# New positions for the steps of all four engines in an attention and mixture-of-experts kernel

## The edit

Only the four tables differ. No step is added or dropped, no instruction has another shape, and the engine that does a step stays. Most of the some 390 lines of the tables differ in a number; these are the lines of VectorE and TensorE for the last six sums and the output, and those for the first stage. A step that has no line keeps its default: `CB` 11, 12 and 13 are at 89.7, 93.7 and 97.7, `HL` 45 at 78.6, `L2` 53, 54 and 55 at 85.5, 86.5 and 87.5; `OA` had 87.55 and TensorE's `OT` keeps 87.6.

```diff
 TENSOR_MOVED
...
+    ('NMT', 0): -0.848,
     ('MX', 1, 0, 0): -0.846,
...
     ('MX', 1, 1, 0): -0.844,
-    ('NMT', 0): -0.842,
...
-    ('L1', 53): 73.0729,
...
-    ('L2', 44): 77.3812,
...
+    ('L1', 53): 76.3922,
+    ('L1', 54): 77.425,
+    ('L1', 55): 77.4688,
+    ('L2', 44): 77.5126,
     ('L2', 45): 77.5563,
     ('L2', 46): 77.575,
-    ('L1', 54): 77.6352,
     ('L2', 47): 77.6954,
-    ('L1', 55): 77.8157,
-    ('OT', 1): 88.5}
...
+    ('OA',): 86.0,
+    ('OT', 1): 88.5,
+    ('OB', 2): 89.0,
+    ('OB', 3): 89.2}
...
 VECTOR_MOVED
...
+    ('CB', 7): 77.299,
+    ('HID', 43): 78.0058,
+    ('CB', 8): 78.1456,
+    ('HL', 41): 78.213,
     ('HID', 47): 78.2804,
-    ('CB', 8): 83.521,
-    ('CB', 9): 86.5222,
-    ('HID', 51): 86.6377,
-    ('HL', 49): 86.6954,
-    ('CB', 10): 86.9659,
-    ('HL', 53): 87.2364,
-    ('HID', 55): 88.4682,
+    ('CB', 9): 78.4402,
+    ('HL', 49): 80.2198,
+    ('HID', 51): 81.0298,
+    ('CB', 10): 84.1331,
+    ('HID', 55): 85.6848,
+    ('HL', 53): 87.6924,
+    ('OT',): 120.85,
+    ('OB', 2): 144.0,
+    ('OB', 3): 144.5,
     ('OT', 1): 144.5}
```

More of the change, by code:

```diff
@@ L154 @@
     ('KS', 2, 0, 256): -0.9157,
-    ('MX', 0, 1, 0): -0.9028,
-    ('MX', 0, 2, 0): -0.89,
+    ('MX', 0, 1, 0): -0.9064,
+    ('MX', 0, 2, 0): -0.8904,
     ('MX', 0, 3, 0): -0.8837,
+    ('NMT', 0): -0.848,
     ('MX', 1, 0, 0): -0.846,
+    ('KS', 3, 0, 256): -0.845,
+    ('ST', 0, 0, 0): -0.8445,
     ('MX', 1, 1, 0): -0.844,
-    ('NMT', 0): -0.842,
[L161 to L167, removed]
+    ('ST', 0, 1, 0): 1.2542,
+    ('QS', 2, 0, 256): 1.4739,
+    ('MX', 1, 2, 0): 1.6071,
     ('MX', 1, 3, 0): 1.7023,
+    ('YT', 1): 1.7404,
+    ('ST', 0, 2, 0): 1.785,
+    ('ST', 0, 3, 0): 1.8296,
+    ('MX', 2, 0, 0): 1.8742,
     ('KP', 1): 2.0521,
-    ('ST', 0, 3, 0): 2.474,
-    ('MX', 2, 0, 0): 2.7279,
     ('NMT', 1): 3.5299,
-    ('QP', 1): 3.8312,
+    ('QP', 1): 3.9193,
+    ('MX', 2, 1, 0): 4.0995,
+    ('ST', 1, 0, 0): 4.2797,
     ('VP', 0): 4.4793,
[L175 to L178, removed]
+    ('MX', 2, 2, 0): 4.7225,
+    ('ST', 1, 1, 0): 4.9657,
+    ('KS', 0, 256, 256): 5.1296,
     ('QS', 0, 256, 256): 5.1296,
     ('QS', 3, 0, 256): 5.1296,
-    ('ST', 1, 1, 0): 5.1296,
     ('ST', 1, 2, 0): 5.1297,
-    ('ST', 1, 3, 0): 6.5594,
+    ('ST', 1, 3, 0): 6.0486,
     ('MX', 2, 3, 0): 6.5797,
     ('PV', 0, 1): 7.05,
+    ('NMT', 2): 7.1281,
     ('MX', 3, 0, 0): 7.2063,
[L187 to L190, removed]
+    ('MX', 3, 1, 0): 8.2308,
+    ('VP', 1): 8.256,
     ('ST', 2, 0, 0): 8.2812,
-    ('ST', 2, 1, 0): 8.2916,
-    ('MX', 3, 2, 0): 8.3019,
     ('MX', 3, 3, 0): 8.427,
-    ('NT', 0): 9.3983,
+    ('KS', 1, 256, 256): 9.1214,
+    ('ST', 2, 1, 0): 9.3463,
+    ('NT', 0): 9.5712,
+    ('MX', 3, 2, 0): 9.6289,
     ('ST', 2, 2, 0): 9.9272,
@@ L199 @@
     ('MX', 4, 0, 0): 11.5146,
-    ('ST', 2, 3, 0): 11.5198,
-    ('MX', 4, 0, 1): 11.7978,
+    ('MX', 4, 0, 1): 11.5172,
     ('NMT', 3): 12.0757,
-    ('KS', 2, 256, 256): 12.3511,
-    ('MX', 4, 1, 0): 13.0233,
+    ('ST', 2, 3, 0): 12.7864,
+    ('MX', 4, 1, 0): 12.8456,
+    ('KS', 2, 256, 256): 12.9048,
     ('MX', 4, 1, 1): 13.6954,
[L206 to L213, removed]
+    ('ST', 3, 0, 0): 13.8946,
+    ('MX', 4, 2, 0): 13.9943,
+    ('QS', 1, 256, 256): 14.0939,
+    ('ST', 3, 1, 0): 14.0992,
+    ('MX', 4, 2, 1): 14.1427,
+    ('ST', 3, 2, 0): 14.2691,
+    ('QS', 2, 256, 256): 14.3132,
+    ('MX', 4, 3, 0): 14.3572,
     ('MX', 4, 3, 1): 14.5296,
@@ L217 @@
     ('MX', 5, 0, 0): 14.5429,
[L218 to L229, removed]
-    ('MX', 5, 3, 0): 16.8172,
[L231 to L237, removed]
-    ('PV', 3, 0): 18.5558,
[L239 to L245, removed]
-    ('ST', 5, 0, 0): 20.2468,
[L247 to L255, removed]
+    ('MX', 5, 0, 1): 14.5994,
+    ('ST', 3, 3, 0): 14.6559,
+    ('MX', 5, 1, 0): 15.5681,
+    ('NMT', 4): 15.5912,
+    ('MX', 5, 1, 1): 15.6143,
+    ('B1T',): 15.7067,
+    ('ST', 4, 0, 0): 15.8132,
+    ('MX', 5, 2, 0): 15.8534,
+    ('ST', 4, 0, 1): 15.8936,
+    ('MX', 5, 2, 1): 16.2935,
+    ('KS', 3, 256, 256): 16.6131,
+    ('MX', 5, 3, 0): 16.8172,
+    ('ST', 4, 1, 0): 16.8342,
+    ('QS', 3, 256, 256): 16.9407,
+    ('MX', 5, 3, 1): 17.0472,
+    ('ST', 4, 1, 1): 17.4227,
+    ('NT', 1): 17.7981,
+    ('MX', 6, 0, 0): 18.4957,
+    ('ST', 4, 2, 0): 18.5546,
+    ('PV', 3, 0): 18.5558,
+    ('PV', 3, 1): 18.5558,
+    ('ST', 4, 2, 1): 18.5877,
+    ('ST', 4, 3, 0): 18.6234,
+    ('MX', 6, 0, 1): 18.7323,
+    ('NMT', 5): 18.8411,
+    ('MX', 6, 1, 0): 19.0589,
+    ('ST', 4, 3, 1): 19.0684,
+    ('NT', 2): 20.1457,
+    ('MX', 6, 1, 1): 20.1962,
+    ('ST', 5, 0, 0): 20.2468,
+    ('MX', 6, 2, 0): 20.7903,
+    ('MX', 6, 2, 1): 21.1551,
+    ('ST', 5, 0, 1): 21.2422,
+    ('NT', 3): 21.2857,
+    ('ST', 5, 1, 0): 21.3292,
+    ('MX', 6, 3, 0): 21.6773,
+    ('ST', 5, 1, 1): 21.7383,
+    ('MX', 6, 3, 1): 22.0106,
     ('MX', 7, 0, 0): 22.2828,
@@ L259 @@
     ('PV', 4, 1): 22.4658,
[L260 to L265, removed]
+    ('ST', 5, 2, 1): 22.5828,
+    ('MX', 7, 0, 1): 22.612,
+    ('NMT', 6): 22.784,
+    ('AT', 0): 22.9267,
+    ('ST', 5, 3, 0): 23.0694,
+    ('MX', 7, 1, 0): 23.212,
     ('MX', 7, 1, 1): 23.2637,
+    ('ST', 5, 3, 1): 23.3164,
+    ('PV', 4, 2): 23.3559,
     ('PV', 4, 3): 23.6852,
[L268 to L276, removed]
-    ('ST', 6, 1, 0): 26.2732,
[L278 to L281, removed]
+    ('MX', 7, 2, 0): 23.727,
+    ('ST', 6, 0, 0): 23.7479,
+    ('MX', 7, 2, 1): 23.7689,
+    ('ST', 6, 0, 1): 24.5189,
+    ('WO', 0): 24.7869,
+    ('MX', 7, 3, 0): 24.9209,
+    ('ST', 6, 1, 0): 26.2732,
+    ('MX', 7, 3, 1): 26.361,
+    ('ST', 6, 1, 1): 26.4489,
+    ('PV', 5, 0): 26.4707,
+    ('NT', 4): 26.4925,
+    ('ST', 6, 2, 0): 26.5566,
     ('ST', 6, 2, 1): 26.5663,
     ('PV', 5, 1): 26.8235,
+    ('NMT', 7): 26.8852,
     ('ST', 6, 3, 0): 26.9469,
-    ('NMT', 7): 27.7972,
     ('X2T', 0): 27.9984,
     ('PV', 5, 2): 28.05,
-    ('PV', 5, 3): 28.2,
-    ('ST', 6, 3, 1): 28.5276,
+    ('PV', 5, 3): 28.0875,
+    ('ST', 6, 3, 1): 28.125,
     ('ST', 7, 0, 0): 28.9578,
     ('GT', 0): 29.0421,
+    ('NT', 5): 29.0843,
     ('L1', 0): 29.1264,
[L293 to L296, removed]
+    ('ST', 7, 0, 1): 29.8459,
+    ('L1', 1): 29.8498,
+    ('ST', 7, 1, 0): 29.8596,
     ('L1', 2): 29.8694,
-    ('ST', 7, 1, 1): 30.011,
-    ('L1', 3): 30.0417,
+    ('ST', 7, 1, 1): 30.2259,
+    ('L1', 3): 30.318,
     ('ST', 7, 2, 0): 30.4102,
@@ L303 @@
     ('PV', 6, 2): 30.8318,
+    ('PV', 6, 3): 30.8477,
     ('ST', 7, 2, 1): 30.8636,
[L305 to L308, removed]
+    ('ST', 7, 3, 0): 30.8931,
+    ('L1', 4): 30.9225,
     ('L1', 5): 31.88,
-    ('NT', 6): 31.907,
-    ('L1', 6): 31.968,
+    ('ST', 7, 3, 1): 31.8867,
+    ('MKT', 0): 31.8901,
+    ('NT', 6): 31.9383,
+    ('L1', 6): 31.9684,
     ('PV', 7, 0): 31.9985,
-    ('MKT', 0): 32.115,
     ('PV', 7, 1): 32.1175,
@@ L317 @@
     ('L1', 8): 32.1864,
[L318 to L326, removed]
[L327 to L336 removed]
+    ('L1', 9): 32.2375,
@@ L337 @@
+    ('NT', 7): 32.2887,
+    ('L1', 10): 34.2004,
+    ('L2', 0): 34.4952,
+    ('L1', 11): 34.7899,
+    ('AT', 1): 34.8397,
+    ('L2', 1): 35.0541,
+    ('L1', 12): 35.2685,
+    ('L2', 2): 35.3428,
+    ('WO', 1): 35.4172,
+    ('L1', 13): 35.5765,
+    ('L2', 3): 35.6113,
+    ('L2', 4): 35.6461,
+    ('L2', 5): 35.7156,
+    ('L1', 14): 36.4519,
+    ('L1', 15): 36.6258,
+    ('L2', 6): 36.6266,
+    ('L1', 16): 36.6275,
+    ('L1', 17): 37.4737,
     ('X2T', 1): 37.7218,
     ('L2', 7): 37.9552,
-    ('L1', 18): 38.9785,
@@ L340 @@
-    ('L2', 8): 40.0018,
-    ('GT', 1): 40.0463,
-    ('L2', 9): 40.0908,
+    ('L1', 18): 38.211,
+    ('L2', 8): 38.4668,
+    ('GT', 1): 39.2454,
+    ('L2', 9): 41.0785,
     ('L2', 10): 41.4077,
-    ('L1', 19): 42.6355,
+    ('L1', 19): 42.1304,
     ('L2', 11): 42.8531,
[L346 to L354, removed]
@@ L395 @@
-    ('L1', 45): 66.3774,
-    ('L1', 46): 68.4194,
-    ('L2', 35): 69.0024,
+    ('L2', 12): 42.868,
+    ('L1', 20): 42.883,
+    ('L2', 13): 42.8905,
+    ('L1', 21): 42.898,
+    ('L1', 22): 45.5211,
+    ('L1', 23): 46.2944,
+    ('MKT', 1): 46.562,
+    ('L2', 14): 46.8296,
+    ('L2', 15): 47.3648,
+    ('L1', 24): 47.4535,
+    ('L2', 16): 47.4634,
+    ('L2', 17): 47.4733,
+    ('L1', 25): 47.4995,
+    ('L1', 26): 48.0542,
+    ('L1', 27): 48.3316,
+    ('L2', 18): 48.609,
+    ('L1', 28): 50.8925,
@@ new lines @@
+    ('L1', 29): 51.2053,
+    ('L2', 19): 51.5181,
+    ('L2', 20): 51.8308,
+    ('L1', 30): 52.0186,
+    ('L2', 21): 52.2064,
+    ('L1', 31): 52.5978,
+    ('L2', 22): 52.9892,
+    ('L1', 32): 55.5829,
+    ('L2', 23): 56.5164,
+    ('L1', 33): 57.4499,
+    ('L1', 34): 57.766,
+    ('L2', 24): 57.8713,
+    ('L1', 35): 58.0427,
+    ('L2', 25): 58.2142,
+    ('L2', 26): 58.3858,
+    ('L1', 36): 58.5575,
+    ('L1', 37): 60.1399,
+    ('L2', 27): 60.3333,
+    ('L2', 28): 60.43,
```

(202 more changed lines are left out.)

264 lines of the change are left out of this document (107 added, 157 removed).

## The program it belongs to

```python
x = x + attn_block(layernorm(x))     # layernorm again inside, 16 heads of 8, causal softmax, wo, residual
xn = layernorm(x)
gate = xn @ W_gate                   # 8 experts, the top 2 are kept
mask = softmax(where(gate >= kth, gate, -inf))
h = relu(xn @ W1[e] + b1[e])         # for every expert e, 128 -> 512
y = h @ W2[e] + b2[e]                # 512 -> 128
out = x + xn + mean_over_e(y * mask)
```

## Where the time went without the edit

| | |
|---|---|
| time, median of 3 | 119.25 us |
| profiled execution | 119.14 us |
| its span, slowest core | 117.4 us |
| spans of the 8 cores | 115.9 to 117.4 us |
| busy share PE, PEld, DVE, ACT, POOL | 92%, 79%, 81%, 66%, 75% |
| share of PE in the chain that ended last | 76% |
| share of DVE in that chain | 12% |

### Its profile

One profiled execution on the slowest core, in us unless ns is written; L12 is line 12 of the kernel. 1 busy time (PEld: TensorE's weight loads), 2 busy tenths in 40 slices (PEclk: granted clock), 3 DMA queues, 4 the chain that ended last, 5 costly groups with the idle time before them and its releaser, 6 DMA issues.

```text
span 117.4 us, 2764 instructions; the slowest of 8 cores (115.9 to 117.4 us)
## 1 busy us (share of the span) xinstructions
...
## 2 busy tenths in 40 slices
...
GB/s 67 126 247 105 0 47 1 17 44 46 86 177 95 129 184 98 88 90 0 146 59 69 29 262 75 0 0 0 8 173 190 0 0 0 0 6 0 0 0 89
DMA packets 9037, 8.07 MB, mean 69 GB/s; under 512 B 1288, under 2 KB 7488, under 8 KB 9024
## 3 DMA queue, kind: packets, MB, share of 16 engines
...
## 4 chain that ended last, share of the span: by engine, by line
PE 76%; DVE 12%; POOL 4%; issue 4%; ACT 1%; DVEq 0%; POOLq 0%
PE st_ps L1643 10%; PE shared L1617 10%; PE pv_ps L1660 9%; PE st_ps L1566 7%; PE shared L1711 5%; PE shared L1713 4%; PE shared L1712 4%; DVE o_sb L1532 2%; PE st_ps L1729 2%; PE shared L1555 2%; PE shared L1583 2%; PE shared L1598 2%; PE st_ps L1730 2%; PE shared L1601 2%; PE st_ps L1732 2%
## 5 line engine op out<-in xcount | busy, mean ns | idle before, releaser
L1414 DVE CUSTOM_DVE_ANT_0 junk<-shared,mask 128x384 f32<-128x384 f32 (+2 forms) x64 | 28.1, 487 | 5.0 <-PE shared L1617 4.0
L1284 ACT ACTIVATE p<-st_ps 128x384 f32<-128x384 f32 (+1 forms) x48 | 24.0, 528 | 4.7 <-PE st_ps L1643 4.1
L1209 POOL TENSOR_TENSOR w_lo<-w_raw,w_hi 128x512 fp32r<-128x512 f32 x16 | 20.9, 1306 | 4.4 <-DVE w_hi L1422 4.4
L1617 PE MATMUL shared<-kz,q 128*128 128x512 f32 (+3 forms) x49 | 18.5, 414 | 1.2 <-ACT kz L1255 0.9
L1203 POOL TENSOR_SCALAR_AFFINE_SELECT p<-p 128x256 f32<-128x256 f32 x32 | 12.7, 415 | 7.6 <-ACT p L1284 7.3
L1643 PE MATMUL st_ps<-q,kz 128*128 128x256 f32 x96 | 17.6, 282 | 0.1
L1643 PEld LDWEIGHTS st_ps<-q,kz 128*128 128x128 f32 x96 | 14.8, 189 | 3.4 <-ACT p L1284 1.9
L1101 POOL TENSOR_TENSOR kz<-p,kz 128x256 fp32r<-128x256 f32 (+1 forms) x15 | 14.1, 951 | 3.8 <-DVE p L1507 3.0
L1711 PE MATMUL shared<-x,w_lo 128*128 128x256 f32 (+1 forms) x44 | 13.9, 316 | 1.1 <-DVE p L1507 0.6
L1325 ACT ACTIVATE kz<-shared,b_t 128x256 fp32r<-128x256 f32 (+1 forms) x17 | 8.6, 503 | 8.3 <-PE shared L1713 8.2
L1101 POOL TENSOR_TENSOR kz<-early,kz 128x256 fp32r<-128x256 f32 x15 | 11.7, 798 | 2.4 <-DVE early L1507 2.1
...
## 6 DMA issues: line engine op xcount, KB each, us to landing
...
```

The source lines that it names most:

```text
L1209: g.tensor_tensor(w_lo[:, n, part], w_raw[:, step[1] % WRAW, :], w_hi[:, n, part].bitcast(F32), ALU.subtract).then_inc(w_lo_ready, 1)
L1284: a.activation(p[:, s % 2, h, 4 * u:4 * u + w // P, :].rearrange("p b q -> p (b q)"), st_ps[:, n % 2, 0:w], ACT.Exp, scale=scale).then_inc ...
L1414: last = v.tensor_tensor_reduce(out=junk[:, n % 2, part], in0=bank_of(step)[:, part], in1=mask[:, S - w:S], op0=ALU.add, op1=ALU.min, scal ...
L1617: last = t.matmul(bank_of(step)[:, at:at + len(heads) * w].rearrange("p (h k) -> p h k", k=w), q1[:, g, i * P:(i + 1) * P], kz[:, g, heads ...
```

## A guess before measuring

The prediction took TensorE to bound the kernel (92% busy, 76% of the chain that ended last), its work unchanged, so only its idle time could be won. The sum: 119.25 - 0.8 - 0.3 - 0.1 = 118.05 us, range 116.9 to 119.3.

## On the chip

The edit saved 2.7% of the run time.

The kernel with the new tables takes 116.02 us (median of 4 runs, 115.45 to 117.16) against 119.28 us (119.2 to 119.67) for the kernel before in the same series: ratio 0.9733, 95% interval 0.9687 to 0.9779.

A forecast was written before the change was run, and what follows sets the result against it.

The forecast's parts named there:

- the wait for CB 8: Expert phase: TensorE's longest wait, 1.0 us until a sum bank was emptied, should vanish; counted as 0.8 us.
- the tail: Last sums and output: CB 11 and CB 12 start about 1 us earlier, L2 54 and 55 fall behind OA; counted 0.3 us.
- NMT: First stage: this step, put ahead of two MX steps, gives tenths that may be lost again; counted 0.1 us.
- The way that the forecast named as the strongest to the slower side: Tail: OA holds TensorE until CB 12, six matmuls follow, new waits eat the 0.8; about 119.95 us; slower chance 0.17.

## Looking back

### Why the prediction was right in its direction and wrong in its size

**The main cause.** Of the step names used here, L1, HID, HL and L2 are the four steps of one chunk of an expert, CB n empties the sum n on VectorE, and OA and OT turn the total at the end. The new order makes the kernel faster because TensorE, whose work is the same, stands still for less time, in three places: the first stage and the attention, the stretch behind the gate of the second half of the tokens, and the wait for sum 8. The order ahead of the experts alone (first stage and attention as after, experts as before) took 117.58 us against 119.23: 1.6 us of the 3.3. The order of the experts brings the rest: the kernel after is another 1.6 us below that, and 2.45 us (115.13 us) where OA, which the new order puts ahead of the last two chunks' L2, is put back behind them. In the experts TensorE is busy for all 26.00 us from 74 to 100 us, where it was busy for 24.92 before.

**The step that failed.** The forecast looked for TensorE's idle time in two places, the wait for CB 8 and the tail. It gave the first stage 0.1 us, and the rest of the attention and the stretch behind the second gate nothing. The two traces put 2.6 of the 3.3 us there, and the runs below bear out most of it.

**CB 8: right.** The forecast had TensorE's wait of 1.0 us for the emptying of sum 8 vanish and counted 0.8. With that single number of the table changed the kernel took 118.19 us against 119.23, 1.0 us less (interval 0.5 to 1.2), and the wait was gone from the list.

**The start: mis-sized by about a factor of ten.** The forecast counted 0.1 us for one step of the first stage, NMT (it adds the negated maxima to the queries), put ahead of two MX steps. With NMT alone moved it came 1.1 us earlier, and from the third NMT on 0.3 us of that were left; the time was 118.79 us against 119.23, with an interval that reaches from almost nothing to 1.1 us, so for this one step the run does not contradict the 0.1. But the new tables order ScalarE's and TensorE's other steps of the first stage as well, and with all of them the lead stays: the first stage's order alone took 117.81 us against 119.13, 1.3 us less, and 0.9 us of lead run unchanged through the whole attention. The forecast looked at one moved step and not at the stage's idle time: TensorE was idle for 0.96 of the 10 us from 14 to 24 us before, 0.09 us after.

**The stretch behind the second gate: not in the sum.** Between 74 and 86 us the kernel after gains 1.5 us on TensorE. Two things of the kernel before stand there. VectorE's last small step of the gate (128x16) took 1.29 us on core 3, where the step ahead of it, of the same size, took 0.17; and HID 19, a chunk's Relu copies on VectorE, came late, so that TensorE waited 0.55 us for it. HID 19 put earlier alone took 118.54 us against 119.4. The gate's step was shortened to 0.17 us by moving two of GpSimd's weight steps, and that alone gave nothing (119.82 us against 119.4; with a third weight step moved, 119.6 against 119.13). The lead of 1.2 us at L2 24 was lost again: with two steps moved TensorE waited 0.9 us for a low part of GpSimd, and in both runs the wait for CB 8 grew, from 1.0 to 1.3 and 1.5 us (medians of the cores). Ahead of CB 8 stands VectorE's own low part HL 45, and with three weight steps moved it took 1.57 to 1.79 us beside GpSimd's, where it took 0.78 to 1.36 before. So the long gate step, which looked like the cause in the two traces, is a cause only of a local delay. Which moves of the experts' order keep the lead in the kernel after was not tried step by step; HID 19 is the one that was shown.

**The tail: a gain forecast, a loss measured.** The forecast counted 0.3 us: the sums 11 and 12 emptied about 1 us earlier, less what OA ahead of the L2 of 54 and 55 costs. The lead, 3.8 us at L2 51, did grow, by 0.8 us at CB 11 and by 0.5 us at CB 12. But OA then held TensorE for 1.07 us until CB 12's add had ended, with six matmuls behind it, and 3.3 us were left at OT. With OA put back behind them the kernel took 115.13 us, 0.9 us less. The way that the forecast named as the strongest to the slower side had one part (OA holds TensorE until CB 12, the last L2s fall behind) that did take place. It cost 0.9 us, and the gains ahead of it outweighed it.

**The sum.** The forecast's terms were 0.8 for CB 8, 0.3 for the tail and 0.1 for NMT. Read from the two traces at OT: -1.1 up to the end of the attention, -1.5 behind the second gate, -1.1 at CB 8, and +0.4 for the rest, the tail's loss less small gains, together -3.3. The single moves can't simply be added: GpSimd's weight steps and CB 8 moved together gave 0.9931 of the time before, CB 8 alone 0.9927; and HID 19 moved alone had 0.5 us of lead at L2 24 and 1.0 us behind CB 8, where TensorE's wait shrank from 1.0 to 0.7 us (medians of the cores), so it takes a part of the same wait.
